# Openings of the second and the last layer moved into the phases ahead of them

**Profiler page.** The page is one execution under the profiler, slowest core; times in us unless marked ns, Lnnn a source line. Parts: engine busy times, 40 slices in busy tenths (PEclk is TensorE's granted clock), DMA queues, the critical chain, the costliest instruction groups (busy, mean ns, idle before and its releaser), DMA issues. The chain is left out here.

```text
span 2051.3 us, 36025 instructions
## 1 busy us (share of the span) xinstructions
PE 1910.6 (93%) x13584; PEld 1541.8 (75%) x13584; DVE 1123.4 (55%) x1962; ACT 1157.0 (56%) x2473; POOL 799.4 (39%) x651
## 2 busy tenths in 40 slices
PE   7999988996989999999999999999999979899995
PEld 5666656775878888888888888888888858655553
DVE  6999977876543333333334333333333275278876
ACT  6888874544236655656656566665666442245442
POOL 1000004453125544545445454454544131256654
PEclk9999999997999999999999999999999989799998
DMA  2000003000023112122232222312221000200000
GB/s 96 24 25 25 25 12 115 23 2 34 31 92 131 67 68 94 52 73 92 68 109 72 73 73 73 102 54 73 73 73 46 7 20 1 71 15 21 17 11 21
DMA packets 34809, 110.35 MB, mean 54 GB/s; under 512 B 3536, under 2 KB 12752, under 8 KB 30032
## 3 DMA queue, kind: packets, MB, share of 16 engines
q1 hardware_dynamic: 34640, 108.05, 15.3%
HBM read 101.75 MB, written 6.29 MB: 53 GB/s over the span
## 5 line engine op out<-in xcount | busy, mean ns | idle before, releaser
L1492 POOL TENSOR_TENSOR l_w<-stage,l_w 128x1024 fp32r<-128x1024 f32 x93 | 221.8, 2385 | 275.3 <-ACT l_w L1530 275.3
L1556 ACT ACTIVATE l_probs<-l_psS,l_peak 128x129 f32<-128x129 f32 x512 | 181.7, 368 | 180.5 <-DVE l_peak L1632 180.0
L808 POOL TENSOR_TENSOR l_s_sb<-l_s_sb,l_peak 128x1024 f32<-128x1024 f32 x96 | 182.9, 1906 | 180.8 <-DVE l_peak L973 180.8
L40 PE MATMUL l_psW<-l_hT,l_w 128*128 128x512 f32 x864 | 241.1, 415 | 5.7 <-POOL l_w L788 2.8
L40 PE MATMUL l_psW<-l_w,l_cT 128*128 128x512 f32 (+2 forms) x960 | 237.3, 387 | 0.0
L40 PE MATMUL l_psW<-l_cT,l_w 128*128 128x512 f32 x864 | 230.7, 403 | 0.1
L1506 POOL TENSOR_TENSOR l_probs<-l_probs,l_rden 128x512 f32<-128x512 f32 x128 | 133.9, 1046 | 227.9 <-DVE l_rden L1635 227.4
L40 PE MATMUL l_psW<-l_w,l_attT 128*128 128x256 f32 x1728 | 217.3, 285 | 3.9 <-DVE l_attT L917 3.8
L40 PEld LDWEIGHTS l_psW<-l_w,l_attT 128*128 128x128 f32 x1728 | 213.9, 193 | 7.8 <-DVE l_attT L917 4.2
L40 PEld LDWEIGHTS l_psW<-l_cT,l_w 128*128 128x128 f32 x864 | 164.5, 192 | 40.0 <-issue 1.2
L1662 DVE TENSOR_TENSOR l_v<-l_psW,l_vb 128x512 f32<-128x512 f32 x128 | 88.4, 691 | 176.0 <-PE l_psW L40 175.9
(11 more groups left out here) (160 smaller groups left out, 3670.9 us busy)
## 6 DMA issues: line engine op xcount, KB each, us to landing
stage<-in_l_qkv SPq DMA_DIRECT2D x32, 1536.0 KB, 6.2
l_cT<-ctxT SPq DMA_DIRECT2D x16, 1024.0 KB, 6.5
l_raw_o<-in_l_o SPq DMA_DIRECT2D x32, 512.0 KB, 3.6
ctxT<-l_cT SPq DMA_DIRECT2D x16, 256.0 KB, 2.0
stage<-in_m_w SPq DMA_DIRECT2D x4, 1024.0 KB, 8.2
l_c_raw<-in_ctx SPq DMA_DIRECT2D x16, 128.0 KB, 2.3
l_vb<-in_l_vrows SPq DMA_DIRECT2D x8, 256.0 KB, 6.5
X<-in_x SPq DMA_DIRECT2D x1, 1792.0 KB, 10.0
```

The source lines that it names most:

```text
L40: ins = pe.matmul(out, lhs(a), rhs(b), start=first and n == 0, stop=last and n == len(terms) - 1)
L808: pool.tensor_tensor(s_sb[:, s % RING], s_sb[:, s % RING], peak[:, s % RING].rearrange("p (n a) -> p n a", a=1) .to_broadcast([P, UNIT, P] ...
L1492: pool.tensor_tensor(w[:, p, 1, at], src, w[:, p, 0, at].bitcast(F32), ALU.subtract).then_inc(w_lo, 1)
L1556: ins = act.activation(probs[:, s % 2, b], psS[:, b, 0:KEYS], ACT.Exp, bias=peak[:, s % 2, b:b + 1], accum_out=den[:, s % 2, b:b + 1])
```

**Starting point.**

| | before |
|---|---|
| median of 3 runs | 2050.23 us (2045.11 to 2051.01) |
| the profiled execution's own time | 2053.23 us |
| its span in the profile | 2051.3 us |
| PE (TensorE matmul) busy | 1910.6 us, 93% |
| PEld (weight load) busy | 1541.8 us, 75% |
| ACT (ScalarE) busy | 1157.0 us, 56% |
| DVE (VectorE) busy | 1123.4 us, 55% |
| POOL (GpSimd) busy | 799.4 us, 39% |

**Computes.**

```python
x = layer0(x, ctx)                                   # softmax(q k^T) v, Wo, + x
h = layer_norm(x, ln1_w, ln1_b)                      # layer 1
q, k, v = h @ q_w + q_b, ctx @ k_w + k_b, ctx @ v_w + v_b
p = softmax(where(mask, q @ k.T / 4, lowest))        # 16 heads of 16
x = (p @ v) @ cproj_w + cproj_b + x
x = x + gelu(layer_norm(x) @ fc_w + fc_b) @ proj_w + proj_b
x = layer2(x, ctx)                                   # its last step:
x = x + gelu(layer_norm(x) @ w_fc1 + b_fc1) @ w_fc2 + b_fc2
q, k, v = x @ Wq + bq, ctx @ Wk + bk, ctx @ Wv + bv  # layer 3
p = softmax(q @ k.T / sqrt(8) + mask)                # 32 heads of 8 on 8 key heads
x = layer_norm((p @ v) @ Wo + bo + x)
```

**Modification.** The heads phase becomes a generator. Its first part allocates what the opening needs (on the other side of memory from the phase ahead) and yields an `Opening`: six functions, one for each engine and one for the freeing of banks, which the phase ahead calls inside its own block. Its second part is the block, which begins with step 0.

- In layer 0 the queue loads columns, context and mask of layer 1 after the store of sequence 5. ScalarE rounds the weights at step 112, GpSimd computes their rest and the norm's root at its end, VectorE takes the statistics at step 122 and normalises at 124, TensorE projects `k0` at 124, transposes at 126 and 128 and projects `q0` at 131 (scores of layer 0 end with step 127, its steps with 144).
- In the MLP of layer 2 ScalarE rounds layer 3's weights behind group 1 and VectorE computes the rest behind group 2. TensorE does `t0` and `t1` ahead of the down projection of group 2, and `q0` and `k0` ahead of that of group 3, the last.
- In layer 1 the statistics of the later groups stand one step later than before, beside the root; the second half of `v` is prepared at step 3 in both layers.
- Memory is arranged anew: layer 0 and the MLPs allocate on the right, the keys of layer 3 lie at the end of `stage`, and a copy in layer 0 is written as a maximum of a tile with itself.

```diff
@@ -135,8 +139,13 @@
     opening = {-4: ("c", 0), -3: ("p0", 0), -2: ("p1", 0), -1: ("v", 0), 1: ("p2", 0), 3: ("p3", 0), 7: ("v", 1),
                9: ("c", 1)}
+    following_uses = {124: "k0", 126: "t0", 128: "t1", 131: "q0"}
+    NEXT_SPLIT, NEXT_STATS, NEXT_NORM, NEXT_ROUND = 112, 122, 124, 130
+
     def use_at(t):
+        if t in following_uses:
+            return following_uses[t], None
         if t in opening:
             return opening[t]
         for name, at in when.items():
...
@@ -207,9 +216,12 @@
             sp.dma_start(cols[:, :], cols_dram).then_inc(weights, 16)
             load(1)
             sp.dma_start(X[:, 2:BATCH, :], x_dram[2:BATCH].rearrange("b p l -> p b l")).then_inc(x_in, 16)
-            if ahead:
-                stage.load(sp, ahead)
+            stage.load(sp, ahead)
             for k in range(BATCH):
+                if k == GROUP + 2:
+                    for sem in c_stored:
+                        sp.wait_ge(sem, 16 * (GROUP // 2))
+                    following.sp(sp)
                 sp.wait_ge(c_lo, k + 1)
                 sp.dma_start(ctxT_dram[k], cT[:, k % 2].rearrange("p s n -> p (s n)").bitcast(F32))\
                     .then_inc(c_stored[k % 2], 16)
@@ -231,6 +243,8 @@
                 pool.tensor_tensor(xcs[:, k % 2, 1, 0], x_row(k), xcs[:, k % 2, 0, 0].bitcast(F32), ALU.subtract).then_inc(x_lo, 1)
                 pool.tensor_tensor(xcs[:, k % 2, 1, 1], c_raw[:, k % 2], xcs[:, k % 2, 0, 1].bitcast(F32),
                                    ALU.subtract).then_inc(x_lo, 1)
+            following.pool(pool, "split")
+            following.pool(pool, "root")
         @block.scalar
         def _(act):
...
                 ps = psW[s % 2]
-                if name == "c":
+                if k is None:
+                    following.act(act, name, ps)
+                elif name == "c":
                     act.wait_ge(c_turned, k + 1)
...
                     split((s + 1) // PAIRS + 1)
+                if s == NEXT_SPLIT:
+                    following.act(act, "split")
+                if s == NEXT_ROUND:
+                    following.act(act, "round")
                 u = s - LAG
                 if 0 <= u < LAST:
...
                             dve.wait_ge(q_built, n - 1)
-                        dve.tensor_copy(hi[:, :, :, TOP], peak[:, n % 2]).then_inc(p_hi, 1)
+                        dve.tensor_tensor(hi[:, :, :, TOP], peak[:, n % 2], peak[:, n % 2], ALU.max).then_inc(p_hi, 1)
                         dve.wait_ge(p_hi, n + 1)
...
                 use(s - 1)
+                if s == NEXT_STATS:
+                    following.dve(dve, "statistics")
+                if s == NEXT_NORM:
+                    following.dve(dve, "normalise")
+                if s == NEXT_ROUND:
+                    following.dve(dve, "round")
         @block.tensor
         def _(pe):
             def bank_free(s):
...
+                if name is None:
+                    return
+                if k is None:
+                    following.freed(pe, name)
+                elif name == "c":
                     pe.wait_ge(c_lo, k + 1)
                 elif name == "v":
                     pe.wait_ge(v_set, k + 1)
...
             def use(s):
                 name, k = use_at(s)
                 if name is None:
                     return
-                bank_free(s - 2)
+                before = s - 2
+                while before > STEPS[0] and use_at(before)[0] is None:
+                    before -= 2
+                bank_free(before)
                 ps = psW[s % 2]
-                if name == "c":
+                if k is None:
+                    if name == "t0":
+                        pe.wait_ge(x_set, GROUP)
+                    following.pe(pe, name, ps)
+                elif name == "c":
                     pe.wait_ge(c_in[k % 2], 16 * (k // 2 + 1))
                     for j in range(KT):
...
@@ -627,13 +669,13 @@
     if first:
         when = {"k1": 0, "q1": 1, "t0": -6, "t1": -5, "k0": -4, "v0": -3, "q0": -2, "v1": -1,
                 "a0": PG + 5, "a1": PG + 6, "o0": PG + 8, "o1": PG + 9}
-        STATS, RSTD, NORM, ROUND = -9, -8, -7, -4
+        STATS, RSTD, NORM, ROUND = -8, -7, -7, -4
     else:
...
         when = {"k1": 2, "q1": 4, "t0": -6, "t1": -5, "q0": -4, "k0": -3, "v0": 0,
                 "a0": PG + 5, "a1": PG + 6, "o0": PG + 8, "o1": PG + 9}
         Y_STATS, Y_RSTD, Y_NORM, Y_SCALE, Y_SHIFT = PG + 10, PG + 11, PG + 12, PG + 13, PG + 14
     BIASED = PG + 4
-    STEPS = range(-10, UNITS + 16)
+    STEPS = range(UNITS + 16)
     def unit(s):
...
         mask = t.sb("mask", [P, 2, TOK])
-        mask_raw = t.sb("mask_raw", [P, 2, TOK // 4], I32) if first else None
         q_t = t.sb("q_t", [P, QT, TOK])
-        k_t = t.sb("k_t", [P, QT, GROUP, WIDE, P])
+        if first:
...
+            psW = []
+        else:
+            last = stage.raw.shape[1]
+            k_t = stage.raw[:, last - QT * TOK * WIDE:last].rearrange("p (n b i k) -> p n b i k", n=QT, b=GROUP, i=WIDE)
+            hT = t.sb("hT", [P, 2, KT, TOK], F32R)
+            psW = [t.bank(f"psW{i}") for i in range(2)]
+        (cols_in, rows_in, w_hi, w_lo, mask_set, q_sum, k_sum, v_sum, q_set, k_set, v_set, v_zero, v_ones, scored, masked, peaked, eased, turned, expd, pved, o_out, o_turned, r_done,
...
+
+        def bank(kind, n, G):
+            return psW[place[kind, n, G] % 2]
+
+        def act_split(act, k):
+            act.wait_ge(w_in[k], 16)
+            act.activation(w[:, 0, k], w_raw[:, k], ACT.Copy).then_inc(w_hi, 1)
+
+        def split(eng, k):
+            eng.wait_ge(w_hi, k + 1)
+            eng.tensor_tensor(w[:, 1, k], w_raw[:, k], w[:, 0, k].bitcast(F32), ALU.subtract).then_inc(w_lo, 1)
+
+        def act_round(act, G):
+            for k in range(KT):
+                act.wait_ge(ln.s_affine, G * KT + k + 1)
+                if G > 0:
+                    act.wait_ge(q_sum, G * QT)
+                ln.act_hi_tile(act, k)
+
+        def open_mask(dve, G):
+            dve.wait_ge(mask_in[G % 2], G // 2 * 16 + 16)
+            dve.tensor_scalar(mask[:, G % 2], mask_raw[:, G % 2].bitcast(U8), -1.0, F32_LOWEST, ALU.add, ALU.mult)\
+                .then_inc(mask_set, 1)
+
+        def sp_opens(sp):
+            sp.dma_start(cols[:, :], cols_dram).then_inc(cols_in, 16)
+            load(sp, 0)
+            load_mask(sp, 0)
+
+        def act_opens(act, what, ps=None):
+            if what == "split":
+                for k in range(KT):
+                    act_split(act, k)
+            elif what == "round":
+                act_round(act, 0)
+            else:
+                act.wait_ge(cols_in, 16)
+                act_use(act, what[0], int(what[1]), 0, ps)
+
+        def dve_opens(dve, what, ps=None):
+            if what == "split":
+                for k in range(KT):
+                    split(dve, k)
+            elif what == "statistics":
+                ln.dve_statistics(dve, 0, lambda b: x_row(0, b))
+            elif what == "normalise":
+                ln.dve_normalise(dve, 0, lambda b: x_row(0, b))
+            elif what == "round":
+                ln.dve_lo(dve, 0)
+                open_mask(dve, 0)
+            else:
+                dve_use(dve, what[0], int(what[1]), 0, ps)
+
+        def pool_opens(pool, what):
+            if what == "split":
+                for k in range(KT):
+                    split(pool, k)
+            else:
+                ln.pool_setup(pool)
+                ln.pool_rstd(pool, 0)
+
+        def pe_opens(pe, what, ps):
+            pe_use(pe, what[0], int(what[1]), 0, ps)
+
+        def freed(pe, what):
+            bank_free(pe, what[0], int(what[1]), 0)
+
+        yield Opening(sp_opens, act_opens, dve_opens, pool_opens, pe_opens, freed), psW
+
+        rows = t.sb("rows", [P, NR])
+        cT.append(t.sb("cT1", [P, GROUP, 2, KT, P], F32R))
...
@@ -749,12 +977,9 @@
                     sp.dma_start(out_dram[G * GROUP:(G + 1) * GROUP].rearrange("b q d -> q b d"), y[:, :, :])\
                         .then_inc(stored, 16)
-            sp.dma_start(cols[:, :], cols_dram).then_inc(cols_in, 16)
-            load(0)
-            load_mask(0)
             sp.dma_start(rows[:, :], rows_dram.to_broadcast([P, NR])).then_inc(rows_in, 16)
-            load(1)
-            load_mask(1)
+            load(sp, 1)
+            load_mask(sp, 1)
             if ahead:
                 sp.wait_ge(w_lo, 2)
...
                 store(G)
             if not first:
@@ -780,15 +1005,9 @@
                 pool.wait_ge(v_zero, half + 1)
                 pool.memset(v[:, half, :, :, DH:DH + 1], 1.0).then_inc(v_ones, 1)
-            if first:
-                ln.pool_setup(pool)
-            else:
+            if not first:
                 pool.memset(y_power[:, :], -0.5).then_inc(power_set, 1)
-                pool.wait_ge(w_hi, 2)
```

(212 more changed lines are left out.)

167 lines of the change are left out of this document (36 added, 131 removed).

**Forecast.** No engine was taken as full at either place; a chain from engine to engine behind a block boundary was the bound. Gains of 8.7 + 5 + 6, about 19.5 us, gave 2031 us, range 2020 to 2041.

**Effect.** Faster: a run takes 0.82% less time than it did.

| | before | after |
|---|---|---|
| median of 6 runs each | 2046.36 us (2041.48 to 2051.01) | 2031.2 us (2028.48 to 2034.49) |
| ratio, 95% interval | 1 | 0.9918 (0.9895 to 0.9942) |
| span of the profiled execution | 2051.3 us | 2029.2 us |

The kernel is faster by 15.2 us between the medians, by 0.82% by the ratio (16.8 us of 2046.4, interval 11.9 to 21.5). The two profiled executions lie 22.1 us apart, more than the medians, because the one of before (2053.23 us) was slower than all six of its runs in the table.

The account below looks back on a forecast made before the run.

Parts of the forecast that it names:

- All but the boundary, some 0.4 us, goes out of each stretch: Last residual to first scores, 12.6 us in layer 3 and 13.4 in layer 1: only some 0.4 us of each stays.
- Layer 3's opening adds about 3.5 us to the MLP: MLP ahead of layer 3: TensorE's two projections and eight transposes add about 3.5 us; scores start about 8.7 us earlier.
- Inserted work lengthens layer 0 by 5 us: Layer 0's last steps: statistics, normalising, keys and queries lengthen the chain waiting for VectorE's peaks, and the tail, by 5 us.
- The moved statistics cost 1.5 us in layer 1: Layer 1: group 1's statistics stand between its first units instead of in the opening, costing 1.5 us.
- Layer 1 keeps about 6 us: Layer 1's opening: of the 13 us taken out, about 6 stay as gain after the additions.
- A second gain of 5 us in layer 3: Behind layer 3's first scores: 16 us at clock 0.50 would run at full clock; 5 us of a possible 7 counted.
- The slow way: Inserted steps stall layer 0 and the MLP, at twice the additions with clock still low: about 2056 us; slower, chance 0.03.

**Why the prediction was right.**

The main cause of the gain is that two stretches in which no engine was full, each of some 13 us between the last residual of one phase and the first scores of the next, now run beside other work: the stretch shrank from 13.45 to 0.48 us in layer 1 and from 12.59 to 0.47 us in layer 3. With layer 1's opening alone ahead the kernel is 7.4 us faster (interval 4.1 to 10.7), with layer 3's alone 13.9 us (9.6 to 18.0), and with both put back into their blocks, the rearranged memory kept, it takes 1.0002 of the time before (0.9987 to 1.0018). So the openings are the cause, and the rearrangement has no share that is clear of the noise.

- *Forecast 2031 us in 2020 to 2041, measured 2031.2.* The gain forecast was 19.5 us from a median of 2050.2 of three runs. Measured, it is 15.2 us between the medians of six and 16.8 us by the ratio (11.9 to 21.5), from 2046.4. 23 later runs of the kernel before had their median at 2050.4, so which end of that interval is the nearer stays open. The agreement to a fraction of a us is luck: the terms below missed in both directions.
- *"All but the boundary, some 0.4 us, goes out of each stretch": right.* 0.48 and 0.47 us were left.
- *Layer 3's opening adds about 3.5 us to the MLP, as two projections of 1.64 us and eight transposes: the pieces were right and their sum was not.* The projections alone make 3.28; with the transposes it should have been some 4.3. The pieces took 1.52, 1.53 and 1.04 us, 4.1 together, and the MLP took 121.1 us on the average of two executions with the opening in it and 117.3 of three without: 3.8 us. The rest of the opening fitted beside it but for one wait of 0.41 us, when the weights' rest on VectorE (2.50 us in one piece) held up the first units of the last group.
- *Inserted work lengthens layer 0 by 5 us: too small, 6.6 us.* What the sum left out is ScalarE's rounding of the weights (2.00 us); it delayed VectorE's next peaks by 1.8 us, nearly its full length. ScalarE was busy for 80% of the loop (223.2 of 280 us) and still had no hole of 2 us at that step.
- *The moved statistics cost 1.5 us in layer 1: hidden, then found.* In the change, the low clock behind the boundary covered them. Where the clock was at 1.00 there, TensorE waited for VectorE instead, 1.29 us when matmuls that nobody reads filled its pauses and 1.30 us with both openings back. Two delays stood side by side, and the later one counts.
- *Layer 1 keeps about 6 us: too little.* The stages give 8.5 us (473.1 against 481.6): 13.0, less 6.6, and about 2 from the stretch between the first scores and the MLP, which took 158.8, 157.2 and 155.2 us in the three executions with the opening in the block and 154.8 and 155.0 in the two with it ahead. Whether these 2 us are a lasting effect stays open with so few executions.
- *A second gain of 5 us in layer 3, since TensorE comes without a pause and so at the full clock: the reason failed, and the size is 3.0 us where it can be read.* The clock stood at 0.50 from 1764.8 to 1774.8 us although TensorE had been busy up to 1.2 us before the first scores. Up to the sixth score unit 3.0 us came of it, because 10 us instead of some 16 ran at that level; over the whole of layer 3 the stages give 16.7 us (285.8 against 269.2), 4.6 beyond the 12.1 of its first stretch, within the spread of single executions. With matmuls that nobody reads filling the pause at the boundary, down to 0.45 us, the second unit still took 2.08 us. With matmuls of 512 columns instead of 64 behind the first unit, the second and third ran at 1.13 us, and the clock fell only behind a wait of 1.50 us for VectorE. So the pause at the boundary is not what brings the clock down there. What does stays open: the short matmuls behind the first unit come first, a wait for VectorE next, and no run had neither.
- *The slow way, "at twice my additions" and with the low clock kept, 2056 us: the figure does not follow.* The additions were 3.5, 5 and 1.5 us; twice their 10 us, against the 25 that go out of the two stretches, is still a gain of 5 us, 2045. It takes about three times the additions to come to 2056. Measured were 3.8 and 6.6 us, and at most 1.3 for the statistics.

The Trainium skill, page "TensorE: Matmul & The Clock Gate", section "A second HAM failure mode: psum-queue depth-cycling", says that short idle times of TensorE between groups of matmuls can let its clock go up and down between two levels. Layer 3's first units show the two levels, 1.13 us a unit at the full clock and 2.08 at half of it. That idle time is the cause they bear out in part: the fall behind the wait of 1.50 us would agree, the fall of the change came within 3.92 us in which TensorE was busy throughout, behind one pause of 1.20 us. The same page, in "Terms", prices the low clock at the time spent in it times the share of pulses lost. By that the 6 us at 0.51 behind layer 1's boundary cost an estimated 3 us. This case does not bear it out: with the clock at 1.00 there the fourth score unit came 1.1 us sooner behind the first, the end of layer 1 no sooner (155.20 us from the first scores instead of 154.83), and the whole kernel no sooner (ratio 0.9925 against 0.9918; the matmuls that kept the clock up put layer 1's start off by 1.0 us themselves).

**What to carry to other kernels.**

Where a phase opens with a chain of short steps in which no engine is full, the chain can be run in the phase ahead, and the gain is the chain's length less what it adds there. Price each inserted piece at its full length on any engine that takes part in the loop, unless the timeline shows a hole of that size at that very step: all 6.6 us of the delay that inserted work made in layer 0 were paid, and in the MLP, where TensorE set the end, little but TensorE's own matmuls, 4.1 us. A low clock is worth what the next engine in line allows; look for the wait that comes after it before counting a gain.

**What was not expected of the hardware.**

The clock fell under work that kept TensorE busy without a gap. In the change it was 0.97 in the 3.92 us from layer 3's first scores, of which TensorE was busy 3.92, and 0.50 right behind; before the fall it had done 4 score matmuls on 32 rows and 24 of 64 columns, and ahead of these stood one pause of 1.20 us. With that pause at 0.45 us the clock fell all the same. In layer 0's tail six matmuls of 512 columns took 2.75 us at a granted clock of 0.52, where the same kind took 1.53 in the MLP, behind waits for VectorE of 0.91 to 1.52 us in each step; in the kernel with layer 1's opening alone they took 1.60.

Such falls also come and go between executions: the kernel before ran from 2039.57 us (mean granted clock 0.978) to 2054.46 us (0.969) in 23 runs, and the kernel with layer 3's opening ahead from 2035.47 to 2037.77 in 4. A difference of a few us between two single traces is therefore not yet an effect; here 22.1 us between the profiled executions stood for 15.2 between the medians.
